# First edge layer of a four-layer graph network: four partial rows folded by TensorE transposes instead of two

### What is the reference?

```python
xs, xv = _split(x, 64, 32)          # 64 scalars, 32 vectors of 3
es, ev = _split(e, 8, 8)            # 8 scalars, 8 vectors of 3
s1 = jnp.einsum('ea,eb,abc->ec', xs, es, W1) * (1.0 / np.sqrt(64 * 8))
s2 = jnp.einsum('eai,ebi,abc->ec', xv, ev, W2) * (1.0 / (np.sqrt(3.0) * np.sqrt(32 * 8)))
v1 = jnp.einsum('ea,ebi,abc->eci', xs, ev, W3) * (1.0 / np.sqrt(64 * 8))
v2 = jnp.einsum('eai,eb,abc->eci', xv, es, W4) * (1.0 / np.sqrt(32 * 8))
tp = concat([(s1 + s2) / sqrt(2), (v1 + v2) / sqrt(2)])
messages = tp @ Wm + bm
agg = jax.ops.segment_sum(messages, row, num_segments=N_NODES)
```

### What was edited?

The four sums of `add4` are no longer added in pairs by DVE. `fold` takes all four of them: per half it makes four accumulating transposes instead of two. The tile `sum4` gets two buffers, `sum2` and its semaphore are gone, and `add4` takes over the wait on `tp_ready`.

```diff
-        sum4 = sb("sum4", [P, 4, FW])
-        sum2 = sb("sum2", [P, 2, 2, FW])
+        sum4 = sb("sum4", [P, 2, 4, FW])
...
                 i, k, n = at
-                need(dve, sum2_done, n)
+                need(dve, tp_ready, n - 1)
                 dve.wait_ge(vprod_done, n + 1)
                 dve.wait_ge(scaled, n + 1)
-                nc.vector.tensor_tensor(sum4[:, :, :], prod[:, k % 2, 0:4, :], prod[:, k % 2, 4:8, :], ALU.add).then_inc(sum4_done, 1)
-
-            def add2(at):
-                if at is None:
-                    return
-                i, k, n = at
-                need(dve, tp_ready, n - 1)
-                dve.wait_ge(sum4_done, n + 1)
-                nc.vector.tensor_tensor(sum2[:, k % 2, :, :], sum4[:, 0:2, :], sum4[:, 2:4, :], ALU.add).then_inc(sum2_done, 1)
+                nc.vector.tensor_tensor(sum4[:, k % 2, :, :], prod[:, k % 2, 0:4, :], prod[:, k % 2, 4:8, :], ALU.add).then_inc(sum4_done, 1)
...
-                add2(tile(i, k - 1))
...
-                pe.wait_ge(sum2_done, n + 1)
+                pe.wait_ge(sum4_done, n + 1)
                 for h in range(2):
-                    for u in range(2):
-                        last = nc.tensor.matmul(p_tp[:, h * P:(h + 1) * P], sum2[:, k % 2, u, h * P:(h + 1) * P], w["ident"][:, :],
-                                                start=(u == 0), stop=(u == 1), is_transpose=True)
+                    for u in range(4):
+                        last = nc.tensor.matmul(p_tp[:, h * P:(h + 1) * P], sum4[:, k % 2, u, h * P:(h + 1) * P], w["ident"][:, :],
+                                                start=(u == 0), stop=(u == 3), is_transpose=True)
```

More of the change, by code:

```diff
@@ L184, in edge_layer0 @@
         t3_ready, t_ready, vprod_done, scaled = sem("t3_ready"), sem("t_ready"), sem("vprod_done"), sem("scaled")
-        sum4_done, sum2_done = sem("sum4_done"), sem("sum2_done")
+        sum4_done = sem("sum4_done")
         tp_ready, tp_copied = sem("tp_ready"), sem("tp_copied")
```

### What did one profiled run look like?

The page is one execution under the profiler, slowest core; times in us unless marked ns, Lnnn a source line. Parts: engine busy times, 40 slices in busy tenths (PEclk is TensorE's granted clock), DMA queues, the critical chain, the costliest instruction groups (busy, mean ns, idle before and its releaser), DMA issues. The chain is left out here.

```text
span 7668.2 us, 165249 instructions
## 1 busy us (share of the span) xinstructions
PE 6424.5 (84%) x39804; PEld 5440.3 (71%) x39804; DVE 5150.4 (67%) x18465; ACT 3627.2 (47%) x10102; POOL 4633.5 (60%) x3930
## 2 busy tenths in 40 slices
PE   8899999999979888888879888888889888888800
PEld 8888888888868766666668766677678666777700
DVE  3399999999968766666668644444468544444478
ACT  3377777777768522222258522222268422222255
POOL 1255656656532488888842488888832578788811
PEclk9999999999989999989889999988989889898855
DMA  7533333333347544444457544444457544444477
GB/s 201 167 70 70 70 71 71 70 71 74 70 134 257 166 73 72 73 71 73 72 147 255 160 74 74 74 75 75 75 180 256 125 74 74 73 75 75 74 246 264
DMA packets 693264, 866.64 MB, mean 113 GB/s; under 512 B 241162, under 2 KB 481774, under 8 KB 693190
## 3 DMA queue, kind: packets, MB, share of 16 engines
q0 software_dynamic: 363776, 514.66, 34.2%
q1 hardware_dynamic: 329126, 350.82, 16.3%
q10 hardware_dynamic: 288, 0.33, 0.0%
HBM read 446.63 MB, written 418.76 MB: 113 GB/s over the span
## 5 line engine op out<-in xcount | busy, mean ns | idle before, releaser
L766 PE MATMUL c_p_z<-s_c_same_b,s_c_mid 128*128 128x256 f32 x3528 | 1307.9, 458 | 339.1 <-DVE s_c_mid L730 336.2
L619 POOL DMA_INDIRECT base<-s_c_out,s_c_slot x784 | 1286.9, 1641 | 275.7 <-issue 236.5
L647 ACT COPY s_c_zt<-c_p_z 128x768 f32<-128x768 f32 x588 | 470.0, 799 | 2018.2 <-PE c_p_z L767 2018.2
L608 POOL DMA_INDIRECT s_c_rows<-table,s_c_from_index x1176 | 1184.0, 1007 | 386.8 <-issue 355.5
L285 POOL DMA_INDIRECT base<-a_out,a_slot x392 | 648.9, 1655 | 636.2 <-PE a_p_xd L467 451.7
L779 PE MATMUL c_p_out<-w_c_out,s_c_zt 128*128 128x160 f32 (+3 forms) x7056 | 1001.5, 295 | 2.3 <-ACT s_c_out L658 1.7
L766 PEld LDWEIGHTS c_p_z<-s_c_same_b,s_c_mid 128*128 128x128 f32 x3528 | 626.2, 222 | 507.6 <-DVE s_c_mid L730 463.1
L779 PEld LDWEIGHTS c_p_out<-w_c_out,s_c_zt 128*128 128x128 f32 x7056 | 964.1, 204 | 2.9 <-ACT s_c_out L658 2.0
L330 ACT ACTIVATE a_prod<-a_tb,a_attr 128x160 f32<-128x160 f32 x3136 | 938.9, 418 | 18.3 <-PE a_tb L452 18.3
L767 PEld LDWEIGHTS c_p_z<-s_c_same_a,s_c_mid 128*128 128x128 f32 x3528 | 793.3, 225 | 144.8
L1160 PE MATMUL n_p_o<-w_node_a,s_n_xta 128*128 128x256 f32 x2352 | 782.4, 414 | 36.8 <-ACT s_n_tout L1022 28.4
(11 more groups left out here) (146 smaller groups left out, 15830.2 us busy)
## 6 DMA issues: line engine op xcount, KB each, us to landing
s_n_src<-base SPq DMA_DIRECT2D x392, 320.0 KB, 3.2
base<-s_n_bout POOLq DMA_DIRECT2D x294, 320.0 KB, 2.5
table<-s_n_tout POOLq DMA_DIRECT2D x294, 320.0 KB, 3.4
s_c_target_row<-dst_row SPq DMA_DIRECT2D x294, 256.0 KB, 3.2
acc<-w_zeros SPq DMA_DIRECT2D x49, 648.0 KB
s_n_agg<-acc SPq DMA_DIRECT2D x98, 324.0 KB, 3.6
f_src<-x SPq DMA_DIRECT2D x98, 322.0 KB, 3.3
base<-f_bout POOLq DMA_DIRECT2D x98, 320.0 KB, 4.0
```

The lines of the kernel that those rows point to most:

```text
L608: pool.indirect_dma_start(rows[:, j, t, :], None, table, bass.IndirectOffsetOnAxis(ap=from_index[:, c, 2 * r + t:2 * r + t + 1], axis=0)). ...
L619: pool.indirect_dma_start(acc, bass.IndirectOffsetOnAxis(ap=slot[:, j % 4, t:t + 1], axis=0), out[:, j % 2, t, :], None, compute_op=ALU.ad ...
L647: nc.scalar.copy(zt[:, j % 2, :, :].rearrange("p k e -> p (k e)"), p_z[j % 2][:, 0:6 * P]).then_inc(z_copied, 1)
L766: nc.tensor.matmul(z, mid[:, s, 1, k, :], same_b[:, s, :], start=True, stop=False)
```

### How long did it take before?

| | |
|---|---|
| median of 3 runs | 7671.01 us (7670.7 to 7675.52) |
| the profiled execution | 7669.84 us, its span 7668.2 us |
| stretch 900 to 1200 us, inside the first edge layer: TensorE busy | 281.85 us |
| the same: DVE busy | 276.46 us |
| the same: ScalarE busy | 218.69 us |
| the same: GpSimd busy | 180.54 us |
| the same: granted TensorE clock | 1.00 |

### Faster or slower?

Change in run time: +0.54%.

The changed kernel takes 7713.69 us (median of 5 runs, 7712.74 to 7716.14) against 7671.01 us before. The ratio is 1.0054, 95% interval 1.004 to 1.0068, so it is 43 us slower. The profiled execution has a span of 7714.5 us.

A forecast was written before the change was run, and what follows sets the result against it. GpSimd and its scatters set the pace at 4.65 us per tile; four transposes make TensorE slowest at 4.76 us. DVE's saving counts nothing; 0.11 us times 392 tiles adds 43 us, giving 7714 us, range 7672 to 7750 us.

The forecast's parts named there:

- the four added transposes: TensorE's fold in the 392 tiles: four more transposes at 0.11 us each cost 0.44 us per tile, 172 us in all.
- TensorE, at 4.32 us per tile where it did not wait: TensorE would go from 4.32 to 4.76 us against 4.65 us now; spare time swallows about three quarters, 43 us shows.
- GpSimd and its scatters: Said to set the 4.65 us pace: ScalarE waits for a scatter in 257 of 258 tiles, 1.16 us on average.
- The step that missed: DVE's removed work, 692 ns per tile or 271 us in all, was called off the path and counted as nothing.
- The new list of DVE: Rival posed with the experiments: DVE's new list, with its wait on the fold, causes the loss; no chance given.
- A slower GpSimd: Rival posed with the experiments: GpSimd, its gathers 1269 ns against 1152 ns before, still sets the pace; no chance given.
- The forecast's way to a faster kernel: TensorE's gaps close, scatters come sooner, tile 4.60 us, 7650 us; faster by over 0.2% had chance 0.09.

### Why was the prediction right, and where a step of it missed?

The forecast was 7714 us, and the kernel takes 7713.69 us. One of its steps missed and did not show in the total. That the total agrees to less than 1 us is partly luck, as the runs themselves spread over 3.4 us.

**The cause of the loss.** The main cause is the four added transposes on TensorE, which take 0.44 us per tile and make TensorE the engine that sets the pace of the first edge layer. In the trace the fold went from 0.60 to 1.04 us and TensorE from 94% busy to 100%. With the eight transposes put into the kernel before and its second DVE addition kept, the time was 1.0057 of before, against 1.0054 for the whole change. With the changed kernel cut back to four transposes it was 0.9968.

**How much of it shows.** The forecast was that TensorE, at 4.32 us per tile where it did not wait, would come to 4.76 us and lie 0.11 us above the 4.65 us that a tile took. A tile takes 4.76 us now, and 392 x 0.11 is the 43 us measured. About three quarters of the added work went into time in which TensorE had waited. Six transposes took 0.9969 of the time before, as four did, while twelve took 1.0267: up to six they cost nothing that can be measured, beyond eight each costs 0.10 to 0.11 us per tile (163 us / 392 / 4 by the times, 0.44 us / 4 by the trace). Between six and eight it is 0.08 us by the times (65 us / 392 / 2) and 0.10 to 0.11 us by the traces.

How TensorE's room is measured matters here. The Trainium skill (Perfetto Trace Analysis, Identifying the Most-Contended Engine) calls the busy share of matmuls no good measure of how close TensorE is to its roofline, and has its headroom judged by MFU (the matmul work done as a share of the peak) or by the busy share of weight loads. MFU was not worked out here. For the weight loads this case does not bear it out: they filled 82% of a stretch before (246.13 of 300 us) and 88% (263.05 of 300 us) when TensorE had no idle time left. Read that way 18% of 4.65 us, 0.84 us, would have been free before, and the four transposes of 0.44 us would have fitted in. The union of the matmul spans showed 94%, and the room was 0.33 of 4.65 us, or 7%.

**What set the pace before.** The forecast named GpSimd and its scatters, busy for only 60% of the time, because ScalarE waited for a scatter to land in nearly every tile. GpSimd's list for a pair of tiles, with one pause of 2.8 us for a scatter to land, took 9.30 us, twice the 4.65 us of a tile. With half the gathers left out the kernel before became 60 us faster; the same edit in the changed kernel gave about 8 us, within the intervals, and TensorE stayed busy for all 300 us of a stretch. Which engine sets the pace was thus read rightly, and it has changed. The gain from leaving out the gathers was misjudged, 60 us instead of 96 to 131 us: a scatter waits for the one ahead to land, and the idle time ahead of it grew from 1.56 to 2.04 us per tile.

**The step that missed.** The removal of 0.69 us of DVE per tile was counted as nothing, as off the path. Alone it is worth something: without the second addition and with four transposes the kernel takes 0.9968 of before, 24 us less. TensorE's matmuls waited for DVE for 0.2 us of 1200 us before, so it did not come that way. But scatters and gathers of GpSimd, which was on the path, were 33 and 37 ns shorter each, and a tile took about 4.60 instead of 4.65 us. That the missing addition made them shorter is likely but was not isolated. With eight transposes this worth is gone, since TensorE is full in either case (1.0054 without the addition and 1.0057 with it). The total came out right because the miss lay in an engine that stopped mattering. The rest of the 271 us of DVE time that went brought nothing even with four transposes.

**The rivals.** The new list of DVE as a cause falls with the kernel of four transposes, which is faster than before and has that list. A slower GpSimd was a rival of the right size, as its gathers took 1269 instead of 1152 ns and 0.117 x 392 is 46 us; it falls with the gathers left out. The forecast's way to a faster kernel, 4.60 us per tile as TensorE's gaps close and scatters come sooner, holds in one half: with four transposes a tile did take about 4.60 us. With eight it could not, since the 4.32 us were already dense and the added 0.44 us came on top in full.

### What carries over to other kernels?

Moving work from one engine to another can pay only if the receiver has that much idle time per tile; compare the added time with the difference between the present period and the receiver's period where it does not wait, not with its busy share over the span. An engine at 60% can be the one that sets the pace when it waits for its own transfers, so look for who waits in every tile. If an engine off the path is relieved, check also whether the instructions of the engine on the path change in length. Here, without the second addition, two more transposes fitted in and four did not.

### What did the runs show of the hardware beyond what was expected?

GpSimd's indirect gathers, always of 128 rows, took from 0.97 to 1.82 us in the changed kernel, and their length went with what DVE did meanwhile. From 600 to 1800 us those that began under the dot products took 1.12 to 1.75 us, those that began under the vector products 0.97 to 1.02 us. From the timeline, GpSimd and DVE:

```profile
1110.07 0.95 DVE L363 TENSOR_TENSOR a_dp<-a_rows,a_attr 128x768 f32<-128x768 f32 x1
1110.34 1.57 POOL L270 DMA_INDIRECT a_rows<-x,a_from_index  x1 [0.30 <-issue]
1110.94 1.22 DVE L373 TENSOR_TENSOR a_sum<-a_prod 128x1024 f32<-128x1024 f32 x1
1112.07 0.95 DVE L383 TENSOR_TENSOR a_prod<-a_tb,a_attr 128x768 f32<-128x768 f32 x1
1112.21 0.97 POOL L270 DMA_INDIRECT a_rows<-x,a_from_index  x1 [0.30 <-DMA base<-a_out,a_slot]
```

The gather under the dot products and the addition of four, which read two operands from SBUF, took 1.57 us; the next one, under the vector products, which read one operand from PSUM, took 0.97 us. The Trainium skill (SBUF — State Buffer, Who interferes with whom) states that a DVE instruction with two SBUF inputs contends with a GpSimd instruction that reads SBUF. The trace agrees in which instructions go with longer gathers, but the gather was not blocked until DVE had ended, and DVE's instructions kept their length. In the kernel before, a gather that began 0.03 us ahead of the second addition took 0.98 us although that addition too reads SBUF twice. A less busy DVE does not make them shorter as such: with twelve transposes DVE was busy for only 215 of 300 us, and the gathers took 1455 ns on average. In these traces the length goes with when the two meet, not with DVE's share of the time. The contention was not tried by itself.

The second point is on reading. In the kernel before, 326.9 us of GpSimd's idle time ahead of scatters stand against TensorE's transposes, 119 times 2.75 us, although a scatter does not wait for these in the program. After the change a pause of the same length (239.9 us, 87 times 2.76 us) stands against the scatter's DMA. The pause is there in both, and the name of its releaser is only the instruction that ended near it.
